# Last layer of a four-layer graph kernel: bias rows added beforehand, scaling moved to ScalarE, last columns in units of 768, 256 and 256

**Profile.** One profiled execution on the slowest core, in us unless ns is written; L12 is line 12 of the kernel. 1 busy time (PEld: TensorE's weight loads), 2 busy tenths in 40 slices (PEclk: granted clock), 3 DMA queues, 4 the chain that ended last, 5 costly groups with the idle time before them and its releaser, 6 DMA issues. The chain is left out here.

```text
span 911.6 us, 13535 instructions
## 1 busy us (share of the span) xinstructions
PE 870.9 (96%) x5104; PEld 537.5 (59%) x5104; DVE 572.8 (63%) x1551; ACT 449.6 (49%) x602; POOL 120.0 (13%) x247
## 2 busy tenths in 40 slices
PE   1998999999999999999999999999999999999994
PEld 1877888886445455545554554686455555675553
DVE  5476878678884766766677778676243332461557
ACT  2566555655895958958777779553000000000000
POOL 1001101002000130132022202122000000010112
PEclk9999999999999999999999999999999999999998
DMA  9999666501010010100100000000000000000012
GB/s 317 298 275 428 251 239 233 141 3 34 12 12 1 2 12 1 12 1 1 12 1 1 6 1 1 4 2 0 1 1 1 1 1 1 1 1 1 24 47 81
DMA packets 23690, 56.09 MB, mean 62 GB/s; under 512 B 8269, under 2 KB 17099, under 8 KB 21067
## 3 DMA queue, kind: packets, MB, share of 16 engines
q1 hardware_dynamic: 23626, 55.24, 19.0%
HBM read 51.81 MB, written 3.42 MB: 61 GB/s over the span
## 5 line engine op out<-in xcount | busy, mean ns | idle before, releaser
L874 PE MATMUL sum<-zone,xs 128*128 128x512 f16 (+1 forms) x1092 | 232.0, 364 | 0.0
L771 PE MATMUL sum<-adj_t,xs 128*128 128x256 fp8e4 (+1 forms) x1688 | 228.1, 292 | 0.7 <-ACT zt L512 0.7
L771 PEld LDWEIGHTS sum<-adj_t,xs 128*128 128x128 f16 x1688 | 164.4, 98 | 50.7 <-ACT zt L512 1.0
L874 PEld LDWEIGHTS sum<-zone,xs 128*128 128x128 f16 x1092 | 106.8, 98 | 112.3
L1283 DVE TENSOR_TENSOR zone<-zone 128x1024 f16<-128x1024 f32 (+1 forms) x91 | 104.4, 1147 | 96.5 <-ACT zone L526 96.5
L857 PE MATMUL sum<-adj_t,xs 128*128 128x512 fp8e4 (+1 forms) x728 | 158.9, 364 | 0.0
L526 ACT ACTIVATE zone<-zone 128x1024 f16<-128x1024 f32 (+1 forms) x91 | 90.1, 991 | 92.6 <-PE sum L874 83.9
L1273 DVE SCALAR_TENSOR_TENSOR zone<-zone,columns,adj_t 128x512 f32<-128x512 f32 (+1 forms) x182 | 120.9, 706 | 2.4 <-ACT zone L463 2.4
L857 PEld LDWEIGHTS sum<-adj_t,xs 128*128 128x128 f16 x728 | 71.2, 98 | 74.1 <-ACT zt L600 0.2
L463 ACT ACTIVATE zone<-slb,columns 128x512 f32<-128x512 f32 (+1 forms) x182 | 114.5, 677 | 0.2
L377 POOL TENSOR_TENSOR little<-little 128x2 f32<-128x2 f32 x52 | 16.9, 324 | 654.6 <-DVE little L1144 403.0
(11 more groups left out here) (158 smaller groups left out, 853.1 us busy)
## 6 DMA issues: line engine op xcount, KB each, us to landing
zone<-in_adj_dram SPq DMA_DIRECT2D x19, 1663.5 KB, 8.4
adj_t<-in_adj_dram SPq DMA_DIRECT2D x4, 1600.0 KB, 8.6
out_dram<-x SPq DMA_DIRECT2D x6, 512.0 KB, 2.9
x<-in_x_dram SPq DMA_DIRECT2D x2, 1280.0 KB, 7.7
zone<-in_adj_dram SPq DMA_DIRECT2D x2, 832.0 KB, 8.7
zone<-in_adj_dram SPq DMA_DIRECT2D x2, 831.5 KB, 11.9
slb<-sl_rows SPq DMA_DIRECT2D x6, 256.0 KB, 4.6
zone<-in_adj_dram SPq DMA_DIRECT2D x1, 1455.6 KB, 8.1
```

What stands on the lines that cost most here:

```text
L771: ins = mm(bank[:, f, 0:width], parts[:, 2 * q + mi, part, f * P:(f + 1) * P], adj_t[:, 2 * q + mi, start:start + width], start=(is_first ...
L874: ins = mm(PA[:, f, 0:width], xs[:, 2 * q + mi, part, f * P:(f + 1) * P], wr[:, g % WRS, wpart, mi, 0:width], start=(q == 0 and mi == 0 an ...
```

**Old kernel.**

| what | before |
|---|---|
| median of 3 runs | 911.91 us (911.19 to 912.36) |
| profiled execution, its own time | 913.37 us |
| its span in the profile | 911.6 us |
| mean granted TensorE clock | 0.996 |
| PE busy, share of the span | 870.9 us, 96% |
| DVE busy, share of the span | 572.8 us, 63% |
| ACT busy, share of the span | 449.6 us, 49% |
| POOL busy, share of the span | 120.0 us, 13% |

**Task.**

```python
x = _layernorm(x + _L2_gnn_ref(x, adj, L2_gnn_W, L2_gnn_b), axis=-1)
x = _layernorm(x + _L3_gnn_ref(x, adj, L3_gnn_W1, L3_gnn_b1, L3_gnn_W2, L3_gnn_b2), axis=-1)

def _L3_gnn_ref(x, adj, W1, b1, W2, b2):
    h = x @ W1.T + b1
    h = h @ W2.T + b2
    A = adj + jnp.eye(adj.shape[0], dtype=adj.dtype)
    rowsum = A.sum(axis=1)
    r_inv_sqrt = jnp.power(rowsum, -0.5)
    r_inv_sqrt = jnp.where(jnp.isinf(r_inv_sqrt), 0.0, r_inv_sqrt)
    A = r_inv_sqrt[:, None] * A * r_inv_sqrt[None, :]
    return A.astype(jnp.float32) @ h.astype(jnp.float32)

def _layernorm(x, axis=-1, eps=1e-05):
    m = jnp.mean(x, axis=axis, keepdims=True)
    v = jnp.var(x, axis=axis, keepdims=True)
    return (x - m) / jnp.sqrt(v + eps)
```

**Change tried.**

1. The last columns form units of 768, 256 and 256 where they formed 1024 and 256.
2. The bias of the last layer, scaled by its column, is added to x in 26 operations of VectorE before the first addition, and no longer inside the cycle of a pair.
3. Layer 4's rows are scaled by ScalarE (scale and shift in one operation, with a shift that POOL makes in two more operations), and no longer by VectorE.
4. ScalarE's copies of the units go alternately to two tiles, `zt` and `ut`.

```diff
-    UNITS = [(u, min(2 * WIDE, NP - u)) for u in range(0, NP, 2 * WIDE)]
+    UNITS = [(0, 1024), (1024, 1024), (2048, 768), (2816, 256), (3072, 256)]
+    UNIT_OF = [u for u, (start, width) in enumerate(UNITS) for _ in range(0, width, P)]
...
-        ztf = zt[:, :, :].rearrange("p k n -> p (k n)")
+        z3 = [tile[:, :, :].rearrange("p k n -> p (k n)") for tile in (zt, ut)]
...
             def shifted_deviation(pair, place, shifts):
+                done = pair if pair < 3 * HALVES else pair - HALVES
                 inverse_deviation(pair, place, pow_done)
                 two = slice(2 * place, 2 * place + 2)
-                pool.wait_ge(pow_done, pair + 1)
+                pool.wait_ge(pow_done, done + 1)
                 g.tensor_tensor(out=nshift[:, two], in0=mv[:, two, 0], in1=rstd[:, two], op=ALU.mult).then_inc(shift_part, 1)
-                pool.wait_ge(shift_part, pair + 1)
+                pool.wait_ge(shift_part, done + 1)
...
-            for pair in range(2 * HALVES, 4 * HALVES):
+            for pair in range(2 * HALVES, 3 * HALVES):
                 inverse_deviation(pair, pair % HALVES % 2)
+            for p in range(0, HALVES):
+                if p > 1:
+                    pool.wait_ge(x_done, 3 * NB + 2 * p - 2)
+                shifted_deviation(3 * HALVES + p, p % 2, pad[:, 0:2])
...
-            for u, (start, width) in enumerate(UNITS):
+            def take_unit(u):
+                start, width = UNITS[u]
                 act.wait_ge(step_done, Q * (SW3 + u + 1))
-                act.wait_ge(prod_done, 3 * NB + 8 * u)
-                a.activation(ztf[:, 0:width], pairs[u % 2][:, :, :].rearrange("p k n -> p (k n)")[:, 0:width],
+                if u > 1:
+                    act.wait_ge(prod_done, 3 * NB + UNITS[u - 1][0] // P)
+                a.activation(z3[u % 2][:, 0:width], pairs[u % 2][:, :, :].rearrange("p k n -> p (k n)")[:, 0:width],
                              ACT.Copy).then_inc(zt_ready, 1)
+
+            def scale_pair(p):
+                act.wait_ge(rstd_done, 3 * HALVES + p + 1)
+                for b in range(2):
+                    k = p % 2 * 2 + b
+                    a.activation(x32[:, 2 * p + b, :], x32[:, 2 * p + b, :], ACT.Identity, scale=rstd[:, k:k + 1],
+                                 bias=nshift[:, k:k + 1]).then_inc(x_done, 1)
+
+            take_unit(0)
+            for u, scaled in ((1, range(0, 4)), (2, range(4, 8)), (3, range(8, HALVES - 3)), (4, range(HALVES - 3, HALVES - 2))):
+                for p in scaled:
+                    scale_pair(p)
+                take_unit(u)
+            scale_pair(HALVES - 2)
+            scale_pair(HALVES - 1)
...
             def products3(n):
-                pe.wait_ge(zt_ready, ZT3 + n // 8 + 1)
+                u = UNIT_OF[n]
+                pe.wait_ge(zt_ready, ZT3 + u + 1)
                 pe.wait_ge(y_done, 3 * NB + n - 1)
-                at = n % 8 * P
-                mm(banks[n % 2][:, 0:D], ztf[:, at:at + P], w2t, start=True, stop=True).then_inc(prod_done, 1)
+                at = n * P - UNITS[u][0]
+                mm(banks[n % 2][:, 0:D], z3[u % 2][:, at:at + P], w2t, start=True, stop=True).then_inc(prod_done, 1)
...
-                    n = 8 * (u - 1)
-                    spots = {j: lambda j=j: (products3(n + 2 * j - 2), products3(n + 2 * j - 1)) for j in range(1, 5)}
+                    n, count = UNITS[u - 1][0] // P, UNITS[u - 1][1] // P
+                    spots = {j: lambda j=j: (products3(n + 2 * j - 2), products3(n + 2 * j - 1)) for j in range(1, count // 2 + 1)}
...
-            def scale3(p):
-                scale_rows(2 * p, 3 * HALVES + p, p % 2)
-
+            def bias_rows():
+                v.tensor_tensor(qcol, qcol, r3b, ALU.mult).then_inc(su_made, 1)
+                dve.wait_ge(su_made, 11)
+                for n in range(NB):
+                    v.scalar_tensor_tensor(out=x32[:, n, :], in0=bias3[:, :], scalar=qcol[:, n:n + 1], in1=x32[:, n, :],
+                                           op0=ALU.mult, op1=ALU.add).then_inc(aff_done, 1)
+
+            def add_products3(p):
+                for b in range(2):
+                    n = 2 * p + b
+                    dve.wait_ge(prod_done, 3 * NB + n + 1)
+                    dve.wait_ge(aff_done, 2 * NB + n + 1)
+                    v.scalar_tensor_tensor(out=x32[:, n, :], in0=banks[b][:, 0:D], scalar=r3b[:, n:n + 1],
+                                           in1=x32[:, n, :], op0=ALU.mult, op1=ALU.add).then_inc(y_done, 1)
+                dve.wait_ge(rstd_done, 3 * HALVES + p - 1)
+                variances(3 * NB + 2 * p, 2 * p, p % 2)
+
+            dve.wait_ge(x_done, 3 * NB)
+            bias_rows()
             for p in range(0, HALVES):
-                add_products(3, p, bias3[:, :], qcol, r3b)
-                if p > 0:
-                    scale3(p - 1)
-            scale3(HALVES - 1)
+                add_products3(p)
```

More of the change, by code:

```diff
@@ L979, in layer3 @@
                 pe.wait_ge(zt_ready, ZT3 + u - 1)
-                pe.wait_ge(diag_added, min(2 * u + 2, CH))
+                pe.wait_ge(diag_added, (start + width + WIDE - 1) // WIDE)
                 if u == 0:
```

**Forecast.** VectorE's 3.2 us a pair bound the end, then TensorE would: 883.9 + 12.2 + 3.4 = 899.5 us. Last additions 4.1 us sooner, tail 0.8 us longer: net 3.3 of 911.9 us, predicted 908.6 us, range 906.8 to 910.2.

**Effect.** The kernel now needs 0.58% less time.

The changed kernel takes 905.85 us (median; 904.89 to 906.49), the kernel before, timed with it, 911.21 us. The ratio is 0.9942, with a 95% interval of 0.9929 to 0.9955: faster by 4.1 to 6.5 us. The predicted time was 908.6 us, its range began at 906.8 us; the direction was right and the gain too small.

A forecast was written before the change was run, and what follows sets the result against it.

The forecast's parts named there:

- VectorE set the end: Last layer's final pairs: VectorE's 3.2 us a pair sets the pace; without bias and scaling, about 1.8 us leaves TensorE bounding.
- 1.8 us is no more than TensorE's own round: Last layer's pairs: VectorE's remaining 1.8 us is no more than two products and eight 256-wide sums take.
- a 256-wide sum: TensorE's last units: each such sum takes 0.12 us instead of 0.22 us for a 512-wide one.
- The tail: After the last additions: added POOL operations, slower scaling on ScalarE and its handover cost about 0.8 us more.
- POOL's two added operations: After the last additions: two more POOL operations of 0.25 to 0.3 us.
- ScalarE's scaling of two blocks: After the last additions: about 0.8 us on ScalarE, replacing 0.74 us on VectorE.
- the earlier end of the 768-column unit: Unit from column 2048: 52 sums at 0.12 instead of 0.22 us bring its end from 889.0 to about 883.9 us.
- The slower outcome: Last pairs: the round through POOL and ScalarE paces them at over 3.2 us, giving about 913.5 us; slower 0.05.

**Why the direction was right and the gain too small.**

**The main cause.** The kernel became faster because VectorE's work for a pair of blocks in the last layer no longer holds up TensorE: a pair took VectorE 3.18 us and takes 1.83 us, while TensorE needs 0.86 us for two products and 0.87 us for the eight 256-wide sums between pairs. VectorE's round is still the longer one by 0.1 us, but with three pairs in a row TensorE did not come to wait, nor with the four in a row of the old units. The bias rows are the part that counts most. Moved alone, they shortened the stretch from the layer's first product to the end of the span from 69.15 to 64.93 us (time ratio 0.9960), where the whole change gives 64.67 us (0.9942). Put back into the changed kernel, they made it 66.72 us (0.9976).

**That VectorE set the end, and would cease to.** The prediction read from the chain of waits that VectorE's 3.2 us a pair set the end, and that about 1.8 us a pair would leave it to TensorE. This held: after the change TensorE's sums and products follow each other without a gap up to the last copy. The claim that 1.8 us is no more than TensorE's own round did not quite hold (1.73 us measured), without effect here. The 26 bias operations cost nothing where they went: they took 10.38 us and were done at 839.76 us, just ahead of the layer's first product, in a stretch where VectorE had been idle for 11.05 us before.

**The term that failed: a 256-wide sum.** The prediction put it at 0.12 us, from sixteen sums shown as 1.91 us in the timeline, and its total of 12.2 us for 104 of them comes to 0.117 us each. Such an entry reaches from the start of the first to the modelled end of the last, so it holds the whole duration of one sum (0.273 us in the mean) beside fifteen steps, and 0.273 + 15 x 0.1095 gives 1.92 us. Back to back, forty of them took 4.38 us in the chain after the change: 0.1095 us. The changed kernel has 156 of them in its last three units, so those units were put too long by 156 x 0.0078 = 1.2 us: the last copy was forecast 57.1 us after the first product and came at 55.9 us. That is nearly all of the 1.2 us between the forecast gain (3.3 us) and the one that the traces show (4.48 us). The granted clock was 1.00 from 880 to 896 us, which is the 2.4 GHz level. The Trainium skill, "TensorE: Matmul & The Clock Gate", section "Wait — 56ns, not 53.3ns?", puts back-to-back matmuls of N columns at N / 2.4 GHz + 2.5 ns apart, which for 256 columns is 109.2 ns; this trace agrees, with 109.5 ns.

**The tail.** Forecast as 0.8 us longer, it grew by 0.64 us (6.00 to 6.64 us from the last addition to the end). The two sizes in it were both off: POOL's two added operations took 0.20 us each, not 0.25 to 0.3, and ScalarE's scaling of two blocks 1.09 us, not 0.8. With handovers, POOL's two operations added 0.55 us and the slower scaling 0.35 us; POOL's other operations and the last stores took 0.26 us less than before, which the forecast did not have. That its 0.8 us came close is in part luck.

**What each part is worth.** The forecast led its sum through the earlier end of the 768-column unit, as if the split were part of the gain. It isn't, beside the others: a 256-wide sum takes half of a 512-wide one (0.1095 against 0.216 us), so the split leaves TensorE's work as it is, and with both other parts the last copy starts 55.9 us after the first product with the old units as with the new ones.

| parts present | stretch, us | time ratio |
|---|---|---|
| none | 69.15 | 1 |
| small units | 66.92 | 0.9976 |
| bias rows ahead | 64.93 | 0.9960 |
| small units, scaling on ScalarE | 66.72 | 0.9976 |
| bias rows ahead, small units | 64.25 | 0.9947 |
| bias rows ahead, scaling on ScalarE | 64.63 | 0.9957 |
| all three | 64.67 | 0.9942 |

The split and the move of the scaling are two ways to the same end, a VectorE that keeps up with TensorE at the last pairs. With the bias gone, either brings the stretch 0.3 to 0.7 us further down, and both together no further than one: the whole change ends its last additions 0.9 us earlier than the bias rows alone do (58.0 against 59.0 us after the first product), but its tail through POOL and ScalarE is 0.67 us longer. The move of the scaling by itself was not measured. The stretches come from one trace each. The intervals of the ratios reach 0.1% or a little more to either side, too wide to rank the four kernels with the bias rows ahead by time.

**What the traces leave over.** The mis-sized sum does not by itself explain a time below the forecast range: 911.91 - 4.48 = 907.4 us would still lie in it. The measured 905.85 us lies 2.75 us below the forecast of 908.6 us: 1.2 us come from the stretch, above all the 256-wide sums, 0.7 us from the base (the forecast stood on a median of 911.91 us from three runs, where six gave 911.21 us), and 0.9 us are left over, since the measured medians differ by 5.4 us and the stretches by 4.48 us. The 4.48 us lie within the interval of the measured gain (4.1 to 6.5 us). In later runs the kernel before took 910.56 us (median of 15) and 910.77 us (13), which would leave 0.2 to 0.4 us, but the changed kernel was not timed along with them. Whether the 0.9 us is more than spread stays open. The slower outcome that the forecast allowed for, pairs paced by POOL and ScalarE, did not come about: no wait of TensorE for them shows in the chain before the last copy.

**What to carry to other kernels.**

Where two engines alternate on a few buffers, first compare what each does per round; taking work out of the slower one's round pays only until the rounds match, and further remedies for the same wait then add nothing. Read the price of a pipelined instruction from a long back-to-back row of the chain, not from a short entry of the timeline that includes the whole duration of the last one. Compare two traces from a point where the kernels part, since a difference ahead of it isn't the change's.

**What the runs showed of the hardware that was not expected.**

ScalarE scaled a 128x256 f32 block from SBUF, with scale and shift columns, in 0.59 us, against 0.38 us for a plain copy of the same size from PSUM; VectorE's scaling took 0.40 us.

The start of the last layer's first product varied by 3.7 us, from 838.78 to 842.45 us in seven traces, though TensorE's work ahead of it was the same in all. The whole difference between the kernel before and the changed one (2.62 us) is there by the third of the 18 blocks of adjacency rows that ScalarE converts out of tile `zone`: it starts at 82.32 us in the one and at 79.69 us in the other. For the DMA of the second of these blocks ScalarE had waited 2.07 us in the kernel before, and not at all in the changed one. What delayed the transfers stays open. The longest DMA issue of the load took 15.25 us before and 13.61 us after, but 14.75 us in the changed kernel with the old units, whose first product started at 839.87 us, as early as that of the changed one.
